# A kernel's first stage reordered: gates projected first, decay sums in two products, keys and values among the waits, experts chosen behind the loop

**Profile.** How to read it: one execution, slowest core, us unless ns; L and a number is a source line. 1 busy time by engine, 2 the same in 40 slices (tenths; PEclk the granted TensorE clock), 3 DMA queues, 4 the chain that set the end, 5 groups by cost and what they waited for, 6 DMA issues and landing times.

```text
span 4366.1 us, 65429 instructions
## 1 busy us (share of the span) xinstructions
PE 3755.1 (86%) x23744; PEld 2977.1 (68%) x23744; DVE 2363.6 (54%) x5172; ACT 1393.3 (32%) x2667; POOL 721.6 (17%) x598
## 2 busy tenths in 40 slices
PE   5777777777499899998989878999779999999997
PEld 3655555555367666666667656777568888888887
DVE  4545555545255655555555634566655555555557
ACT  1333322332233333333432323333233333333332
POOL 0000000000111111111111100000023333333333
PEclk8888888888699989998999887677589999999999
DMA  3012121021667555766566511111030000000001
GB/s 100 20 38 48 38 48 34 23 48 30 171 153 185 165 159 143 166 168 185 135 156 185 147 39 48 41 50 45 21 111 11 13 12 11 11 14 11 11 11 39
DMA packets 155527, 332.32 MB, mean 76 GB/s; under 512 B 21290, under 2 KB 67370, under 8 KB 147250
## 3 DMA queue, kind: packets, MB, share of 16 engines
q1 hardware_dynamic: 155442, 331.19, 29.3%
HBM read 259.28 MB, written 71.86 MB: 76 GB/s over the span
## 4 chain that ended last, share of the span: by engine, by line
issue 49%; PE 40%; POOL 5%; DVE 3%; ACT 1%; DMA 1%; SPq 1%; POOLq 0%; DVEq 0%; ACTq 0%
PE PS L2207 17%; PE PS L2218 9%; PE PS L1548 2%; PE PS L1650 1%; PE PS L1675 1%; POOL rstd L455 1%; PE PS L1594 1%; PE PS L1645 1%; POOL k_low L1316 1%; PE PS L1663 1%; POOL xb L1333 1%; POOL xb L1325 1%; POOL q_low L1316 1%; PE PS L419 1%; PE PS L1136 1%
## 5 line engine op out<-in xcount | busy, mean ns | idle before, releaser
L386 DVE TENSOR_REDUCE neg_max<-PS 128x4 f32<-128x1024 f32 (+1 forms) x384 | 431.6, 1131 | 268.3 <-PE PS L210 265.6
L359 ACT ACTIVATE prob<-PS 128x512 f32<-128x512 f32 (+1 forms) x768 | 389.8, 560 | 353.8 <-PE PS L238 352.6
L2289 DVE SCALAR_TENSOR_TENSOR acc<-PS,route,acc 128x256 f32<-128x256 f32 x1088 | 451.2, 477 | 51.8 <-PE PS L2218 47.4
L455 POOL TENSOR_TENSOR rstd<-var_eps,minus_half 128x2 f32<-128x2 f32 (+1 forms) x128 | 95.6, 747 | 2284.8 <-DVE var_eps L442 2284.8
L2338 POOL TENSOR_TENSOR h_low<-hidden_t,h_high 128x512 fp32r<-128x512 f32 x272 | 351.9, 1294 | 724.8 <-ACT h_high L2255 724.8
L2207 PE MATMUL PS<-x_high,w_high 128*128 128x512 f32 x1088 | 427.6, 393 | 28.5 <-DVEq L2325 28.5
L2207 PE MATMUL PS<-x_low,w_high 128*128 128x512 f32 x1088 | 427.3, 393 | 0.0
L2207 PE MATMUL PS<-x_high,w_low 128*128 128x512 f32 x1088 | 423.8, 390 | 0.0
L2280 DVE TENSOR_TENSOR hidden_t<-silu_g,PS 128x512 f32<-128x512 f32 x272 | 187.1, 688 | 426.2 <-ACT silu_g L2253 426.2
L2253 ACT ACTIVATE silu_g<-PS 128x512 f32<-128x512 f32 x272 | 162.3, 597 | 547.6 <-PE PS L2207 547.6
L2218 PE MATMUL PS<-w_high,h_high 128*128 128x256 f32 x1088 | 307.2, 282 | 6.7 <-POOL h_low L2338 6.7
(11 more groups left out here) (329 smaller groups left out, 6948.7 us busy)
## 6 DMA issues: line engine op xcount, KB each, us to landing
w_down<-in_f_down SPq DMA_DIRECT2D x32, 1408.0 KB, 9.7
w_up<-in_f_up SPq DMA_DIRECT2D x32, 1028.0 KB, 10.1
w_qkv<-in_f_qkv SPq DMA_DIRECT2D x32, 898.0 KB, 11.8
stacked_k<-scratch_k_high SPq DMA_DIRECT2D x96, 256.0 KB, 14.6
w_out<-in_f_out SPq DMA_DIRECT2D x32, 640.0 KB, 14.0
stacked_q<-scratch_q_high SPq DMA_DIRECT2D x64, 256.0 KB, 8.0
w_expert<-in_experts SPq DMA_DIRECT2D x34, 384.0 KB, 3.0
stacked_k<-scratch_k_low SPq DMA_DIRECT2D x48, 256.0 KB, 20.3
```

Of the source, the lines that this page charges most:

```text
L359: act.activation(prob[:, n % PROBS, :, 0:win], src, ACT.Exp, scale=scale).then_inc(a["exp"].sem, 1)
L386: dve.tensor_reduce(neg_max[:, h:h + 2, :].rearrange("p h q -> p (h q)"), src, AX.X, ALU.max, negate=True).then_inc(a["max"].sem, 1)
L2289: last = dve.scalar_tensor_tensor(out=acc[:, tile, :], in0=PS[:, 4 + 2 * (n % 2) + t // 2, (t % 2) * DIM:(t % 2 + 1) * DIM], scalar=route4 ...
```

**Starting point.**

| what | before |
|---|---|
| time, median of 3 runs | 4372.01 us (4370.16 to 4373.9) |
| the profiled execution's own time | 4368.0 us |
| its span | 4366.1 us |
| TensorE (PE) busy | 3755.1 us, 86% |
| VectorE (DVE) busy | 2363.6 us, 54% |
| ScalarE (ACT) busy | 1393.3 us, 32% |
| GpSimd (POOL) busy | 721.6 us, 17% |
| from 150 to 200 us: PE, DVE, ACT busy | 36.29, 29.09, 14.65 us; granted TensorE clock 0.83 |

**Reference program.**

```python
# first attention, per sample of 256 tokens, 16 heads of 16
q = _l2norm(heads(x @ Wq)); k = _l2norm(heads(x @ Wk)); v = heads(x @ Wv)
beta = jax.nn.sigmoid(x @ Wb).transpose(0, 2, 1)
fast_decay = jax.nn.sigmoid(x @ Wfd + bfd).transpose(0, 2, 1)      # slow_decay alike
v_scaled = v * beta_e
k_beta = k * beta_e
hmid = jax.nn.silu(k_beta @ Wtf1 + btf1)
token_flux = jnp.clip(jax.nn.sigmoid(hmid @ Wtf2 + btf2), 0.01, 0.99)
log_fast = jnp.log(fast_decay + 1e-06)
fast_cs = jnp.cumsum(log_fast, axis=-1)
fast_w = jnp.exp(fast_cs[:, :, -1:] - fast_cs)[..., None]
M_fast = jnp.einsum('bhld,bhle->bhde', k_beta * fast_w, v_scaled)
M_fast = M_fast / (fast_w.sum(axis=2)[..., None] + 1e-06)          # M_slow alike
alpha = 0.5 + 0.3 * token_flux
o = alpha * (q @ M_fast) + (1.0 - alpha) * (q @ M_slow)
x = _layernorm(x + o @ Wo)
# windowed attention over ctx (keys and queries rotated), then
x = _layernorm(x + attention(x, ctx) @ wo_w + wo_b)                # x2
# choice of experts for each sample
gate_logits = x.mean(axis=1) @ gate_w.T + gate_b
_, top_idx = jax.lax.top_k(gate_logits, 2)
gate_weights = jax.nn.softmax(gate_logits, axis=-1)
```

**Change tried.** The query-key projection moves to the head of each turn, and the gates are projected next into a bank of their own, before the values; the context's keys follow. The suffix sums of the log decays are made in two products instead of six, and the sums of the decays in two instead of four. The rotation of the keys stands ahead of the scaling of the memory on VectorE. The hidden layer uses the Silu function of ScalarE. The transposed copy of `x2` of a turn is made in the next turn, by four copies that also sum the columns; the means go into `meanT`, and the experts of all 16 samples are chosen behind the loop. Half of the value projection stands ahead of the wait for `o`. On the DMA queue, the columns of `x2` are stored in the next turn.

```diff
--- before.py
+++ after.py
...
-            def mix(it, final):
-
+            def body(it, first):
+
+                project_qk(it)
                 for t in range(TILES):
                     for ki in range(KT):
-                        last = pe.matmul(PS[:, 4 + t, 0:DIM + 48], xT[:, ki, tokens(t)], wvg[:, ki, :],
+                        last = pe.matmul(PS[:, 6, t * 48:(t + 1) * 48], xT[:, ki, tokens(t)], wvg[:, ki, DIM:DIM + 48],
                                          start=(ki == 0), stop=(ki == 1))
+                last.then_inc(one["gates"].sem, 1)
+                if not first:
+                    pe.wait_ge(*one["var"](it - 1, 3))
+                for t in range(TILES):
+                    for ki in range(KT):
+                        last = pe.matmul(PS[:, 4 + t // 2, (t % 2) * DIM:(t % 2 + 1) * DIM], xT[:, ki, tokens(t)],
+                                         wvg[:, ki, 0:DIM], start=(ki == 0), stop=(ki == 1))
                 last.then_inc(one["vg"].sem, 1)
+                for blk in range(2):
+                    if blk:
+                        pe.wait_ge(*one["gz"](it, 1))
+                    for ki in range(KT):
+                        last = pe.matmul(PS[:, 7 - blk, :], xwk[:, ki, blk * P:(blk + 1) * P], cT[:, ki, :],
+                                         start=(ki == 0), stop=(ki == 1))
+                last.then_inc(one["k"].sem, 1)
+
+                pe.wait_ge(*one["qn"](it, 1))
+                pe.wait_ge(*one["logd"](it, 1))
+                by_sample = lambda ap: ap.rearrange("p (s t) h -> p s t h", t=2)
+                pe.matmul(PS[:, 0, 0:P], after[:, :], log_decay[:, :, :].rearrange("p t h -> p (t h)"), start=True, stop=False)
+                pe.matmul(by_sample(PS[:, 0, 0:P].rearrange("p (t h) -> p t h", t=TILES))[:, :, 0, :], ones[:, :],
+                          by_sample(log_decay[:, :, :])[:, :, 1, :], start=False, stop=True).then_inc(one["suffix"].sem, 1)
...
-                    first, second = log_decay[:, 2 * s, :], log_decay[:, 2 * s + 1, :]
-                    pe.matmul(PS[:, 0, 64 * s:64 * s + 32], after[:, :], first, start=True, stop=False)
-                    pe.matmul(PS[:, 0, 64 * s:64 * s + 32], ones[:, :], second, start=False, stop=True)
-                    last = pe.matmul(PS[:, 0, 64 * s + 32:64 * s + 64], after[:, :], second, start=True, stop=True)
-                last.then_inc(one["suffix"].sem, 1)
...
+                pe.wait_ge(*one["qkT"](it, 1))
+                for tt in range(2):
+                    last = pe.matmul(PS[:, 2, 0:64].rearrange("p (s h) -> p s h", s=2), ones[:, :],
+                                     by_sample(decay[:, :, :])[:, :, tt, :], start=(tt == 0), stop=(tt == 1))
                 last.then_inc(one["mem"].sem, 1)
...
+                if not first:
+                    pe.wait_ge(*one["x2"](it - 1, 1))
+                    pe_turn(pe, y, 4).then_inc(one["x2turned"].sem, 1)
                 for ki in range(KT):
-                    last = pe.matmul(PS[:, 0, :], wtf1[:, ki, :], qkT[:, 2 + ki, :], start=(ki == 0), stop=(ki == 1))
+                    last = pe.matmul(PS[:, 3, :], wtf1[:, ki, :], qkT[:, 2 + ki, :], start=(ki == 0), stop=(ki == 1))
                 last.then_inc(one["hid"].sem, 1)
-
-                for blk in range(2):
-                    for ki in range(KT):
-                        last = pe.matmul(PS[:, 2 + blk, :], xwk[:, ki, blk * P:(blk + 1) * P], cT[:, ki, :],
-                                         start=(ki == 0), stop=(ki == 1))
-                last.then_inc(one["k"].sem, 1)
+                pe.wait_ge(*one["memory"](it, 1))
                 pe.wait_ge(*one["hidden"](it, 1))
...
+                def project_v(tiles):
+                    for t in tiles:
+                        for ki in range(KT):
+                            last = pe.matmul(PS[:, 2 + t // 2, (t % 2) * DIM:(t % 2 + 1) * DIM], cT[:, ki, tokens(t)],
+                                             xwv[:, ki, :], start=(ki == 0), stop=(ki == 1))
+                    return last
+
+                project_v(range(2))
                 pe.wait_ge(*one["o"](it, 1))
                 pe_turn(pe, o, 6).then_inc(one["oturned"].sem, 1)
-                for t in range(TILES):
-                    for ki in range(KT):
-                        last = pe.matmul(PS[:, 4 + t // 2, (t % 2) * DIM:(t % 2 + 1) * DIM], cT[:, ki, tokens(t)],
-                                         xwv[:, ki, :], start=(ki == 0), stop=(ki == 1))
-                last.then_inc(one["v"].sem, 1)
+                project_v(range(2, TILES)).then_inc(one["v"].sem, 1)
...
-                if not final:
-                    project_qk(it + 1)
-                pe.wait_ge(*one["x2"](it, 1))
-                pe_turn(pe, y, 6).then_inc(one["x2turned"].sem, 1)
...
+            body(0, True)
+            with pe.Fori(1, PAIRS) as it:
+                body(it, False)
+
+            pe.wait_ge(*one["x2"](PAIRS - 1, 1))
+            pe_turn(pe, y, 6).then_inc(one["x2turned"].sem, 1)
+            pe.wait_ge(*one["meanT"](0, 1))
+            for n in range(BATCH):
+                for ki in range(KT):
+                    last = pe.matmul(PS[0:1, 0, n * 8:n * 8 + EXPERTS0], meanT[:, n * 2 + ki:n * 2 + ki + 1],
+                                     gate0[:, ki, :], start=(ki == 0), stop=(ki == 1))
+            last.then_inc(one["logits"].sem, 1)
+            pe.wait_ge(*one["chosen"](0, 1))
+            pe.matmul(PS[:, 1, 0:2 * BATCH], ones[0:1, :], chosen_weight[:, :], start=True, stop=True)\
+                .then_inc(one["spread"].sem, 1)
...
+            def turned_x2(it, bank):
+                act.wait_ge(*one["x2turned"](it, 1))
+                act.wait_ge(*stored1(it, 0))
+                for b in range(2):
+                    for k in range(KT):
+                        last = act.activation(
+                            yT[:, k, 2 * b * P:2 * (b + 1) * P].rearrange("p (t j) -> p t j", t=2),
+                            PS[:, bank + b, :].rearrange("p (t k j) -> p t k j", t=2, k=2)[:, :, k, :], ACT.Copy,
+                            accum_out=mean4[:, 2 * b + k:2 * b + k + 1])
+                last.then_inc(one["x2T"].sem, 1)
+
+            def body(it, first):
...
+                act.wait_ge(*one["kT"](it, 1))
+                act.activation(k_high[:, :, :], kT[:, :, :], ACT.Copy).then_inc(one["khigh"].sem, 1)
+                if not first:
+                    turned_x2(it - 1, 4)
                 act.wait_ge(*one["hid"](it, 1))
-                act.activation(hid_exp[:, :], PS[:, 0, :], ACT.Exp, bias=nbtf1[:, :], scale=-1.0)\
-                    .then_inc(one["hexp"].sem, 1)
+                act.activation(hid[:, :], PS[:, 3, :], ACT.Silu, bias=btf1[:, :]).then_inc(one["hidden"].sem, 1)
...
+                dve.wait_ge(*one["gates"](it, 1))
+                dve.tensor_tensor(gate_sb[:, :, :], PS[:, 6, 0:TILES * 48].rearrange("p (t g) -> p t g", t=TILES),
+                                  decay_bias[:, :].unsqueeze(1).to_broadcast([P, TILES, 48]),
+                                  ALU.add).then_inc(one["gz"].sem, 1)
...
-                link(dve, dve_chain, dve.tensor_tensor(
-                    qk[:, :, :].rearrange("p t (h e) -> p (t h) e", e=HD),
-                    PS[:, 0:4, :].rearrange("p t (h e) -> p (t h) e", e=HD),
-                    inv_norm[:, :].unsqueeze(2).to_broadcast([P, P, HD]), ALU.mult))
-                dve.wait_ge(*one["vg"](it, 1))
-                dve.tensor_tensor(gate_sb[:, :, :], PS[:, 4:8, DIM:DIM + 48],
-                                  decay_bias[:, :].unsqueeze(1).to_broadcast([P, TILES, 48]),
-                                  ALU.add).then_inc(one["gz"].sem, 1)
-
                 dve.wait_ge(*one["gexp"](it, 1))
                 link(dve, dve_chain, dve.tensor_scalar(gate_exp[:, :, :], gate_exp[:, :, :], 1.0, None, ALU.add))
                 dve.reciprocal(sig[:, :, :], gate_exp[:, :, :]).then_inc(one["sig"].sem, 1)
+                dve.tensor_tensor(
+                    qk[:, :, :].rearrange("p t (h e) -> p (t h) e", e=HD),
+                    PS[:, 0:4, :].rearrange("p t (h e) -> p (t h) e", e=HD),
+                    inv_norm[:, :].unsqueeze(2).to_broadcast([P, P, HD]), ALU.mult).then_inc(one["qn"].sem, 1)
+                dve.wait_ge(*one["qn"](it, 1))
                 dve.wait_ge(*one["sig"](it, 1))
-                dve.tensor_tensor(heads(vs[:, :, :]), heads(PS[:, 4:8, 0:DIM]), spread(sig[:, :, 0:HEADS]), ALU.mult)
+                dve.wait_ge(*one["vg"](it, 1))
...
-                dve.wait_ge(*one["hexp"](it, 1))
-                link(dve, dve_chain, dve.tensor_scalar(hid_exp[:, :], hid_exp[:, :], 1.0, None, ALU.add))
-                link(dve, dve_chain, dve.reciprocal(hid_exp[:, :], hid_exp[:, :]))
-                dve.scalar_tensor_tensor(out=hid[:, :], in0=PS[:, 0, :], scalar=btf1[:, :], in1=hid_exp[:, :],
-                                         op0=ALU.add, op1=ALU.mult).then_inc(one["hidden"].sem, 1)
...
```

(114 more changed lines are left out.)

104 lines of the change are left out of this document (30 added, 74 removed).

**Predicted.** No engine is full; a serial walk up to `o` before each of eight turns' attention bounds the stage. 7 x 6.1 + 8 x 7 + 8 x 2.8 = 121 us, about 111 net: 4261 us, 8 in 10 between 4238 and 4303.

**Effect.** The kernel now needs 3.1% less time.

The changed kernel takes 4235.8 us (median of 4 runs, 4231.17 to 4245.85) against 4371.09 us before (4368.32 to 4373.9). The ratio is 0.9694, with a 95% interval of 0.9675 to 0.9712. The profiled execution has a span of 4229.2 us, 136.9 us less than the 4366.1 before.

A forecast was written before the change was run, and what follows sets the result against it.

The forecast's parts named there:

- The choice of experts held the square of queries and keys back: Head of each turn: ScalarE serves the choice before squaring; with the choice behind the loop, 6.1 us saved in seven turns.
- as forecast for that run: Choice alone moved behind the loop: square 6.1 us earlier in seven turns, less 8 us for sixteen samples, about 4336 us.
- The walk to `o`, 7 us in every turn: Square's start to end of `o`: new order and Silu cut 44.2 us to about 37 us, 7 saved in every turn.
- The values, 2.8 us a turn: Between turning of `o` and output projection: half the 5.09 us value projection moves into the wait, 2.5 to 3 us saved.
- Choosing for sixteen samples at once: After the loop: choosing experts for all sixteen samples costs an estimated 7 us more than one old turn's choice.
- The 3 us held back for signals: Signals between engines: a little expected lost, part of the step from 121 us to about 111 us net.
- The rival that table loads and added products would cost 10 us a turn: On the walk: ScalarE's loads and summing copies, key and gate projections cost 10 us a turn net, near 4390 us; slower 0.04.

**Why the prediction was right on the way and too small in size.**

**Main cause.** The stage got faster because each turn's attention starts earlier behind a shorter serial walk; the work itself stayed nearly the same. A turn of the first stage went from 133.1 us to 112.9 to 116.1 us: 9.4 us less from the square of queries and keys to the end of `o`, 6.2 us less between the attention's end and that square, 4.0 us less between `o` and the output projection, and up to 2.3 us given back in the stretch with the query projections. With the choice of experts alone moved behind the loop the kernel took 4334.4 us against 4375.1 us, 41 us less. With Silu and the split of the values both undone, and all else of the change kept, it took 4278.0 us against the changed kernel's 4235.8 us, 42 us more. The rest of the 135 us, some 52 us by difference if the parts add up, is the order of gates, sums and key rotation and the combining of `o` in two halves; no run has that part by itself.

**The choice of experts held the square of queries and keys back: right, with some luck.** Forecast were 6.1 us in seven turns. From the attention's end to the next square the trace has 7.47 us for 13.63, 6.2 us less. The prediction took VectorE's last copy, which ended at 164.74 us, for the end of what the square waited on. ScalarE had finished its part of the choice at 163.44 us, and a table load of 1.28 us filled the rest up to the square; in seven turns of the changed kernel no load stands there. That copy and load ended together is chance. With the choice alone moved behind the loop the kernel took 41 us less, as forecast for that run, and this is partly luck too: in most of its turns the walk to `o` was 2.1 us longer and the attention 2.6 us shorter.

**The walk to `o`, 7 us in every turn: the step that failed most.** The prediction followed the new order with the old durations and came to about 37 us from the square to the end of `o`. It is 34.8 us for 44.1, 9.4 us saved, and 12.6 us in the first turn (31.9 us for 44.6). That makes 78 us instead of 56. The order foreseen is there: TensorE waits 2.27 us instead of 7.33 us ahead of the decay sums, which take 1.1 us instead of 2.8 us, and Silu with its table load ends 2.0 us after the last summing copy, where before the add, reciprocal and product took 4.6 us. In the trace the 9.4 us divide into four: the decay sums start 3.4 us earlier after the square, the scaled memory is ready another 1.1 us earlier, the last products, which need the hidden layer, start another 3.5 us earlier, and `o` ends 2.7 us behind these products instead of 4.1 us. The last of the four, 1.4 us a turn and 11 us in all, the prediction doesn't name: VectorE now combines the first half of `o` while TensorE works on the second. The first turn adds 3 us: it has no earlier `x2` to turn and sum, and its last products took 3.70 us at a granted clock of 1.00, where they took 5.39 us at 0.68 in the second. Where the other 8 us of the 22 were missed stays open, since the 37 us aren't broken down.

In the changed kernel with the hidden layer made as before, the walk was 4.7 us longer. ScalarE's table load shows 1283 ns in the profile; a load starts 0.02 us after the function before it, and the exponential or Silu starts within 0.02 us of its end. The Trainium skill, "ScalarE: Activation LUTs", section "What ACT_TABLE_LOAD costs", has the same 1283 ns and about 1380 ns of drain for each switch; this trace shows no such drain.

**The values, 2.8 us a turn: the mechanism was right, the size wrong, and what it is worth is less sure.** Half of the value projection was to move into TensorE's wait for `o`. From the end of `o` to the output projection it is 4.0 us less, 32 us in eight turns instead of 22. The projection priced at 5.09 us had run at a mean granted clock of 0.65 after a 4 us wait of TensorE; its halves take 1.89 us each at 1.00. But with the values put back behind `o` the changed kernel took 4239.6 us, which can't be told from its 4235.8 us. In that kernel's profiled execution 3.2 us were lost at that place in seven of the eight turns, but the stretch with the query projections came out at 18.5 us in every turn instead of 21.0 us in four of the eight; its first stage was 16 us longer, by one execution of each kernel. By these two executions the split was worth 16 us, half of the 32 us of its place, and by the medians less.

**What was not in the sum: TensorE's clock.** The prediction took each product's duration from the old trace as if it were fixed. The stretch with the query projections, whose own work the change doesn't touch, went from 18.7 us to 21.0 us in four turns and to 19.6 us in the first, 9 us in all. In the four turns both projections took 3.78 us, and where the clock was read they ran at 0.50; before, the two took 3.40 and 1.99 us. With ten idle products in the wait ahead of them the changed kernel did more work and took 4221.9 us, 14 us less, with both projections at 2.0 us and TensorE at 1.00: this cost is the clock's. The idle products also shift the turn, but with the values put behind `o` as well, which shifts it otherwise, both projections again took 1.99 us in all eight turns. The Trainium skill, "TensorE: Matmul & The Clock Gate", section "Part 1: The HAM clock gate", says that the default state is throttled and that activity releases it; the trace agrees, with 0.50 behind a wait of 7.0 us and 1.00 with the wait filled.

**The end of the stage.** Choosing for sixteen samples at once was priced 7 us over one turn's choice; from the last sum to the written weights the trace has 17.5 us for 14.7, 2.7 us more. The 3 us held back for signals weren't lost either.

**The sum.** 7 x 6.2 + 78 + 32 - 9 = 144 us, less 2.7 us: the first stage gave about 142 us where 111 us were forecast, and the walk's 78 us for 56 are the greater part of the difference. In the trace the last weight of the choice is written 142.6 us earlier, at 954.84 us for 1097.40. Of that 136.9 us reach the profiled span: a later stage that the change doesn't touch, from the last product with `w_down` to the first copy of `w_expert`, took 622.9 us for 613.8 us, and the others 3.5 us less. With the choice alone moved that stage took 613.5 us, in the five kernels made from the changed one 618.5 to 622.5 us, each by one execution; so the longer stage goes with the new order, and why wasn't tested. The measured 4235.8 us lies 2 us below the range. The rival that table loads and added products would cost 10 us a turn didn't come: they fell mostly into waits. In seven turns the hidden layer, behind the summing copies and the load, was ready 1.0 us after the memory.

**What to carry to other kernels.**

In a loop whose turns begin with a serial walk over the engines, look for what a step waits on without needing its result (here the square behind the choice of experts), and take that out first. Read a product's duration together with the granted clock of its stretch: a step priced behind a long wait of TensorE may take half as long once the wait is filled, and another one further on may then take twice as long. Don't judge a part of a reorder by undoing it alone: Silu and the split values undone singly cost 14 and 4 us by the median times, both together 42 us. By the first stage in one profiled execution of each it was 20, 16 and 45 us, so the direction is the same and the size isn't sure.

**What the runs showed of the hardware that was not expected.**

Turns of different kernels came out at the same length. Without Silu these sections' lengths were different from those of the kernel with the whole value projection put back behind `o` (walk 39.5 and 34.6 us, `o` to output projection 2.7 and 5.9 us, query section 19.7 and 18.5 us, attention 47.4 and 49.9 us), and yet their turns have medians of 116.07 and 116.06 us, and two of the changed kernel's turns are 116.07 and 116.06 us long. The attention, the same instructions in all of them, took 47.3 us at a granted clock of 0.96 and 49.9 us at 0.91. Which of the two a turn gets goes with shifts of a few microseconds upstream; what decides it wasn't tested.

Ten products that nobody reads, put into TensorE's wait of 2.9 us ahead of the query projections, made the kernel faster by 14 us, although they delayed the first step behind them by 1.3 us a turn.
